# Mamba step sizes: the logarithm of softplus through a sigmoid, with two quadratic factors instead of four

## The chip, the cores and the metric

The kernel runs as one program on one core of a Trainium2 chip. The metric is the device time of one execution in microseconds. A core has five engines that run their own instruction streams: TensorE (PE) for matmuls, VectorE (DVE), ScalarE (ACT), GpSimd (POOL) and SyncE (SP), which here issues the DMAs. Each engine executes its own stream in order, and semaphores order the streams among each other.

## The reference, cut to what matters

The whole computation is a stack of a two-layer Mamba block, a routed attention, a second attention with relative positions and a mixture of experts, on 2 sequences of 1024 tokens with 128 channels. The change touches only the step size `delta` of the two Mamba layers and the sign of `A`:

```python
dt, Bm, Cm = jnp.split(dBC, [DT_RANK, DT_RANK + D_STATE], axis=-1)
delta = jax.nn.softplus(jnp.einsum('blr,er->ble', dt, Wdt) + bdt)
A = -jnp.exp(A_log)
deltaA = jnp.exp(delta[..., None] * A)
BX = (delta * xc)[..., None] * Bm[:, :, None, :]
hs = jax.lax.associative_scan(_scan_op, (deltaA, BX), axis=1)[1]
```

There are 256 inner channels and 16 states. Softplus of v is max(v, 0) + log(1 + exp(-|v|)).

## The kernel before

`mamba_layer` (L232) runs once for each of the two layers. Channels lie on the 128 partitions and tokens along the free dimension. The 256 channels are two halves m, the 2 sequences are b, and a unit u = 2b + m is a tile of 128 channels by 1024 tokens; a layer has four units. A chunk is 512 tokens, one PSUM bank; a unit in PSUM takes two banks, `DL[u]` and the next.

The order is written out by hand, as one stream for each engine, with semaphores. Around the change it is this. ACT finishes the Silus of x and z (`silu_of_x`, L555). TensorE makes `dbc`, that is dt, B and C, for sequence 0 and then for sequence 1 (`make_dbc`, L419), and ACT copies it out of PSUM (`copy_dbc`, L560). TensorE then multiplies dt by `Wdt` for each unit (`make_delta`, L428). From the second copy of a sequence, SP stores the B rows to DRAM, POOL splits the C rows into bfloat16 parts (L364, L367), SP gathers these parts, and after that SP loads B rows, each spread over 128 partitions, into a ring of four (L344).

The step sizes come in these steps for each unit. VectorE writes max(v + bias, 0) from PSUM into `du` (`positive`, L671). ACT writes |v + bias| into `flat` (L585) and exp of its negative over it (L588). The logarithm is log(1 + e) = e times a polynomial of degree 8 in e, written as four quadratic factors of the form (slope e + shift)^2 + constant. For each factor ACT writes the Square, with a per-partition bias column from `log_shifts`, over the unit's PSUM banks (L602), and VectorE adds the constant and multiplies the running product by it (L693). `factor_order` interleaves the two units of a pair: units 0 and 1 go through all their factors, then units 2 and 3. Last, VectorE adds `du` to the product, which gives `delta` (L700). In the four streams, ACT does both copies of sequence 1's `dbc` after the first Square of unit 1 (k = 2), and the exponentials of units 2 and 3 when pair 0 is through; VectorE does `positive(2)` and `positive(3)` ahead of its product number k = 6 of 16.

The decay rates `rate` are exp(A_log), written by ACT before the first Abs (L576), and negated by VectorE ahead of its first product (L682). `neg` counts the two.

Behind the step sizes come 64 steps g, one for each unit and state. POOL multiplies delta by x (L375) and the result by the B row (L390, `drive`); ACT makes the decay exp(rate * delta) in PSUM (`decays`, L620); VectorE runs the scan over 1024 tokens (L710) and weighs half of its result by C (L719); TensorE turns the other half (L481), ACT scales it (L630), and TensorE sums both in PSUM (L493, L496) on top of a first sum with `Dp` (`start_sum`, L503). ACT copies the turned C columns (L607) after it has waited for `neg` to reach 2 and before the first decay. TensorE makes those columns (L464) when the last product of unit 0 is done.

An activation function belongs to a table of ACT; where the next function is in another table, the program has an ACT_TABLE_LOAD ahead of it, recorded with the line of the instruction behind it.

Of the kernel before, what the change touches and what calls it, by code (L numbers as in the profile page):

```python
# [3 lines left out]

# [3 lines left out]
ALU = mybir.AluOpType  # L8
ACT = mybir.ActivationFunctionType
AX = mybir.AxisListType  # L10

P = 128
NB = 2
SEQ = 1024
# [7 lines left out]
NH2 = ED // P  # L22
NS = 16
# [192 lines left out]
                                         op0=ALU.mult, op1=ALU.mult).then_inc(normed, 1)  # L216


def log1p_factors(degree=8):


    import numpy as np
    f = lambda e: np.log1p(e) / e
    poly = np.polynomial.chebyshev.Chebyshev.interpolate(f, degree, domain=[0, 1])\
        .convert(kind=np.polynomial.Polynomial, domain=[-1, 1], window=[-1, 1])
    s = poly.coef[-1] ** (1 / degree)
    roots = [z for z in poly.roots() if z.imag > 0]
    assert len(roots) == degree // 2
    return float(s), [(float(-s * z.real), float((s * z.imag) ** 2)) for z in roots]


def mamba_layer(nc, core, T, A, L, b_dram):  # L232

    h, ps = T["hT"], T["ps"]
    n = f"m{L}_"
    with ExitStack() as st:
        def sb(name, shape, dt=F32):
            return core.sb(st, n + name, shape, dt)

        def sem(name):  # L240
            return core.sem(n + name)
# [10 lines left out]
        chan = sb("chan", [P, NH2, NCONV + 3 + NS])  # L252
        TAP, CB, BDT, DP, AL = 0, NCONV, NCONV + 1, NCONV + 2, NCONV + 3
        rate = sb("rate", [P, NH2, NS])
# [3 lines left out]
        delta = sb("delta", [P, NH2, TOK])  # L258
        du = sb("du", [P, NH2, TOK])
        flat = sb("flat", [P, NB * NH2 * SEQ])  # L260
# [13 lines left out]
        turned = sb("turned", [P, 2, CH])  # L274
        table = sb("table", [P, 1])
        slope, factors = log1p_factors()
        shifts = sb("log_shifts", [P, len(factors)])


        factor_order = [(2 * len(factors) * p + 2 * i + j, 2 * p + j, i)  # L280
# [1 line left out]
        DL = (4, 2, 0, 6)  # L282
# [5 lines left out]
        small = sem("small")  # L288
        neg = sem("neg")
        dbc_ready, dt_copied, split_step = sem("dbc"), sem("dt"), sem("split")  # L290
        b_stored, c_stacked = [sem(f"bstored{b}") for b in range(NB)], [sem(f"cstacked{b}") for b in range(NB)]
        dl_ready, ab_ready, ex_ready = (sem(x) for x in ("dl", "abs", "exp"))
        row_loaded = [sem(f"row{i}") for i in range(RING)]
        c_spread, ct_ready, ct_copied = sem("cspread"), sem("ctready"), sem("ctcopied")
        h_turned, h_scaled = sem("hturned"), sem("hscaled")
# [8 lines left out]
        def place(g):  # L304

            u, n = divmod(g, NS)
            b, m = divmod(u, NH2)
            return b, n, m
# [37 lines left out]
        @block.gpsimd  # L346
        def _(pool):
            for m in range(NH2):
                pool.memset(wx[:, m, RK + NS:RK + 2 * NS], 0.0).then_inc(wx_zero, 1)
            pool.wait_ge(loaded, 112)  # L350
            for m in range(NH2):
                pool.tensor_scalar(diag_d[:, m, :], T["ident"][:, :], chan[:, m, DP:DP + 1], None, ALU.mult)\
                    .then_inc(small, 1)
            for i, (shift, _) in enumerate(factors):
                pool.memset(shifts[:, i:i + 1], shift).then_inc(small, 1)
            pool.wait_ge(small, NH2 + len(factors))
            for b in range(NB):
                own = dbc[CROW, b * SEQ:b * SEQ + CH]
                pool.wait_ge(dt_copied, 2 * b + 2)
                for k in range(NPART):  # L360
                    p = parts[CROW, k, b, :]
                    if k or b:
                        pool.wait_ge(split_step, 5 * b + 2 * k)
                    pool.tensor_copy(p, own).then_inc(split_step, 1)  # L364
                    if k < NPART - 1:
                        pool.wait_ge(split_step, 5 * b + 2 * k + 1)
                        pool.tensor_tensor(own, own, p, ALU.subtract).then_inc(split_step, 1)  # L367

            pool.wait_ge(split_step, 5 * NB)

            def input_step(b, m):

                t = slice(b * SEQ, (b + 1) * SEQ)
                pool.wait_ge(delta_ready, NH2 * b + m + 1)
                pool.tensor_tensor(du[:, m, t], delta[:, m, t], xs[:, m, t], ALU.mult).then_inc(du_ready, 1)  # L375

            input_step(0, 0)
            input_step(0, 1)
            for g in range(G):
                b, n, m = place(g)  # L380
                if g in (NS // 2, NS + NS // 2):
                    input_step(1, g // NS)
                if n == 0:
                    pool.wait_ge(du_ready, NH2 * b + m + 1)
                pool.wait_ge(row_loaded[g % RING], 16 * (g // RING + 1))
                if g < RING:
                    pool.wait_ge(delta_ready, g + 1)
                else:
                    pool.wait_ge(scanned, g - RING + 1)
                pool.tensor_tensor(drive[:, g % RING, :], du[:, m, b * SEQ:(b + 1) * SEQ], brow[:, g % RING, :], ALU.mult)\  # L390
                    .then_inc(drive_ready, 1)
# [135 lines left out]
        def _(act):  # L527
# [23 lines left out]
            def silu_of_x(b, m):  # L551

                t = slice(b * SEQ, (b + 1) * SEQ)
                act.wait_ge(conv_done, NH2 * b + m + 1)
                act.activation(xs[:, m, t], xs[:, m, t], ACT.Silu, bias=chan[:, m, CB:CB + 1]).then_inc(xs_ready, 1)  # L555

            def copy_dbc(c, bank):

                act.wait_ge(dbc_ready, c + 1)
                act.activation(dbc[:, chunk(c)], ps[0:ROWS, bank, :], ACT.Copy).then_inc(dt_copied, 1)  # L560
# [12 lines left out]
            silu_of_x(1, 0)  # L573
            silu_of_z(3, 0)
            silu_of_x(1, 1)
            act.activation(rate[:, :, :], chan[:, :, AL:AL + NS], ACT.Exp).then_inc(neg, 1)  # L576
            act.wait_ge(small, NH2 + len(factors))

            def exponential(u):

                q = slice(u * SEQ, (u + 1) * SEQ)
                bank = DL[u]
                act.wait_ge(dl_ready, u + 1)
                act.wait_ge(vmax, u + 1)
                act.activation(flat[:, q].rearrange("p (a t) -> p a t", a=2), ps[:, bank:bank + 2, :], ACT.Abs,  # L585
                               bias=chan[:, u % NH2, BDT:BDT + 1]).then_inc(ab_ready, 1)
                act.wait_ge(ab_ready, u + 1)
                act.activation(flat[:, q], flat[:, q], ACT.Exp, scale=-1.0).then_inc(ex_ready, 1)  # L588

            for k, u, i in factor_order:  # L590
                if k < 2:
                    exponential(k)
                if k == 2:
                    copy_dbc(2, 6)
                    copy_dbc(3, 7)
                if k == 2 * len(factors):
                    exponential(2)
                    exponential(3)
                act.wait_ge(ex_ready, u + 1)
                if i:  # L600
                    act.wait_ge(log_step, k - 1)
                act.activation(ps[:, DL[u]:DL[u] + 2, :], flat[:, u * SEQ:(u + 1) * SEQ].rearrange("p (a t) -> p a t", a=2),  # L602
                               ACT.Square, scale=slope, bias=shifts[:, i:i + 1]).then_inc(sq_ready, 1)
            act.wait_ge(neg, 2)

# [36 lines left out]
        def _(dve):  # L642
# [35 lines left out]
            convolve(1, 1, 6)  # L678
            positive(0)
            positive(1)  # L680
            dve.wait_ge(neg, 1)
            dve.tensor_scalar(rate[:, :, :], rate[:, :, :], -1.0, None, ALU.mult).then_inc(neg, 1)  # L682
            for k, u, i in factor_order:
                if k == 2 * len(factors) - 2:
                    positive(2)
                    positive(3)
                b, m = divmod(u, NH2)
                t = slice(b * SEQ, (b + 1) * SEQ)
                q = slice(u * SEQ, (u + 1) * SEQ)
                dve.wait_ge(sq_ready, k + 1)  # L690
                if i:
                    dve.wait_ge(log_step, k - 1)
                dve.scalar_tensor_tensor(out=flat2[:, q], in0=ps[:, DL[u]:DL[u] + 2, :].rearrange("p a t -> p (a t)"),  # L693
                                         scalar=factors[i][1], in1=flat2[:, q] if i else flat[:, q],
                                         op0=ALU.add, op1=ALU.mult).then_inc(log_step, 1)
                if i == len(factors) - 1 and u % 2:
                    for v in (u - 1, u):
                        dve.wait_ge(log_step, k + v - u + 1)
                        q = slice(v * SEQ, (v + 1) * SEQ)
                        dve.tensor_tensor(delta[:, v % 2, t], flat2[:, q], du[:, v % 2, t], ALU.add).then_inc(delta_ready, 1)  # L700

            def scan(g):

# [1565 lines left out]
```

## Time and profile before

| | |
|---|---|
| median of 3 runs | 1618.63 us |
| the three runs | 1607.94, 1618.63, 1621.93 us |
| the profiled run, its own time | 1614.94 us |
| its span | 1613.2 us |
| busy: PE, DVE, ACT, POOL | 1384.2, 1097.4, 964.7, 610.8 us |
| mean granted TensorE clock | 0.92 of full |
| step sizes of layer 0 and layer 1 | about 62 to 97 us and 318 to 353 us |
| scan steps of layer 0 and layer 1 | about 97 to 279 us and 353 to 535 us |

Times in the rows are counted from the start of the span. Busy is the time in which an engine had an instruction under way; register, branch and semaphore instructions and DMA issues do not count. In a timeline, neighbouring instructions of the same kind are merged into one row, with the count behind the x, and the brackets tell how long the engine was idle before it and what ended that. "PEclk" is the granted TensorE clock as a share of full speed.

### The profile page before, as it was taken

What the parts mean: (1) busy time and instruction counts of PE and PEld (TensorE: products, weight loads), DVE (VectorE), ACT (ScalarE), POOL (GpSimd) and SP (SyncE); (2) the same over time, 40 slices, a digit from 0 to 9 for tenths busy, and PEclk for the clock granted to TensorE, in tenths of its full rate; (3) what the DMA queues carried; (4) which work ended last, traced back from release to release, by engine and by line L of the source; (5) the groups of instructions that cost most, each with busy time, mean ns of one, the idle gap of its engine ahead of it and who ended that gap; (6) DMA issues with size and microseconds to landing.
All of it is one profiled execution on the core that took longest, in us unless ns stands there. A gap on an engine that the chain in (4) does not pass through costs nothing. (4 is left out here: it accounts for less than half of the span.)

```text
span 1613.2 us, 23787 instructions
## 1 busy us (share of the span) xinstructions
PE 1384.2 (86%) x7959; PEld 784.7 (49%) x7959; DVE 1097.4 (68%) x1952; ACT 964.7 (60%) x1785; POOL 610.8 (38%) x526
## 2 busy tenths in 40 slices
PE   6768889859888849989988379999999999998597
PEld 4334444324444525455546135554555544545496
DVE  1799999589999545555545377776777776771333
ACT  3877776687777335444535346665666666654253
POOL 1288885169888020000003243333333333320263
PEclk8879999969999889999997569998999999998699
DMA  2055552035554010000001566665566655630564
GB/s 60 11 178 182 196 190 84 17 120 197 183 185 154 1 30 1 1 1 1 1 1 71 177 206 190 193 185 168 186 198 184 187 180 172 190 97 1 149 212 148
DMA packets 121861, 197.18 MB, mean 122 GB/s; under 512 B 16180, under 2 KB 91170, under 8 KB 121613
## 3 DMA queue, kind: packets, MB, share of 16 engines
q1 hardware_dynamic: 120077, 192.57, 37.2%
q0 software_dynamic: 1664, 3.09, 0.9%
q8 instruction: 65, 1.06, 0.3%
q14 instruction: 55, 0.45, 0.1%
HBM read 152.93 MB, written 42.30 MB: 121 GB/s over the span
## 5 line engine op out<-in xcount | busy, mean ns | idle before, releaser
L1677 ACT ACTIVATE l_probT<-ps 128x1024 f32<-128x1024 f32 x256 | 260.5, 1020 | 105.6 <-PE ps L1570 104.3
L390 POOL TENSOR_TENSOR m_flat<-m_du,m_brow 128x1024 f32<-128x1024 f32 x128 | 302.3, 2373 | 47.8 <-DVE m_hs L710 44.2
L710 DVE TENSOR_TENSOR_SCAN m_hs<-ps,m_flat 128x1024 f32<-128x1024 f32 x128 | 291.0, 2275 | 0.0
L1480 POOL TENSOR_TENSOR l_band<-l_band,l_rel 128x512 f32<-128x512 f32 x64 | 67.0, 1047 | 346.6 <-DMA l_band<-rel_rows 346.6
L1716 DVE TENSOR_REDUCE l_seen<-ps 128x1 f32<-128x128 f32 (+2 forms) x192 | 119.6, 623 | 105.3 <-PE ps L1541 105.3
L620 ACT ACTIVATE ps<-m_delta,m_rate 128x1024 f32<-128x1024 f32 x128 | 143.2, 1120 | 78.8 <-DVE m_hs L710 78.1
L1718 DVE TENSOR_REDUCE l_seen<-ps 128x1 f32<-128x768 f32 (+2 forms) x192 | 118.5, 617 | 53.4 <-POOL l_band L1485 28.0
L630 ACT ACTIVATE m_turned<-ps,m_c_cols 128x128 f32<-128x128 f32 x512 | 143.9, 362 | 13.6 <-PE ps L481 13.1
L493 PE MATMUL ps<-m_work,ident 128*128 128x512 f32 x256 | 145.7, 651 | 0.0
L1581 PE MATMUL ps<-l_probT,l_vhead 128*32 128x512 f32 x1024 | 138.1, 612 | 5.1 <-ACT l_probT L1677 1.3
L1722 DVE CUSTOM_DVE_ANT_0 l_junk<-ps,l_band 128x384 f32<-128x384 f32 (+1 forms) x256 | 131.6, 514 | 0.0
L1541 PE MATMUL ps<-l_kl,l_qs 75*128 75x512 bf16 (+3 forms) x384 | 110.1, 342 | 16.4 <-DMA l_kr<-qk_parts 16.0
L1133 DVE TENSOR_REDUCE a_nmax<-ps 128x1 f32<-128x1024 f32 x64 | 75.4, 1219 | 68.6 <-PE ps L1006 68.6
L1570 PE MATMUL ps<-ident,l_band 128*128 128x128 f32 x704 | 121.9, 277 | 0.0
L1655 ACT ACTIVATE l_rel<-ps 128x257 f32<-128x257 f32 x256 | 95.5, 381 | 34.3 <-PE ps L1519 19.6
L481 PE MATMUL ps<-ident,m_hs 128*128 128x128 f32 x512 | 84.6, 289 | 36.1 <-DVE m_hs L710 32.8
L1565 PE MATMUL ps<-l_qs,l_kl 78*128 78x512 bf16 (+3 forms) x384 | 106.8, 333 | 8.8 <-DMA l_qs<-l_nrow 8.8
L1036 ACT ACTIVATE a_probT<-ps 128x512 f32<-128x512 f32 x64 | 38.2, 597 | 120.7 <-PE ps L938 120.7
L1570 PEld LDWEIGHTS ps<-ident,l_band 128*128 128x128 f32 x704 | 91.7, 143 | 26.8 <-issue 2.0
L1207 POOL MEMSET p_consts<- 1x3072 bf16 x1 | 2.6, 2647 | 253.5 <-POOLq L160 253.5
L496 PEld LDWEIGHTS ps<-ident,m_turned 128*128 128x128 f32 x512 | 64.8, 142 | 68.9 <-issue 67.2
L1541 PE MATMUL ps<-l_kr,l_qs 75*128 75x256 bf16 (+3 forms) x320 | 90.5, 333 | 0.0
(285 smaller groups left out, 2585.0 us busy)
## 6 DMA issues: line engine op xcount, KB each, us to landing
m_brow<-b_rows SPq DMA_DIRECT2D x128, 512.0 KB, 3.7
l_band<-rel_rows SPq DMA_DIRECT2D x64, 768.0 KB, 5.6
rel_rows<-l_rel SPq DMA_DIRECT2D x64, 514.0 KB, 6.2
e_w<-in_w SPq DMA_DIRECT2D x23, 512.0 KB, 4.8
qk_parts<-p_part SPq DMA_DIRECT2D x9, 512.0 KB, 2.7
l_qs<-qk_parts SPq DMA_DIRECT2D x96, 48.0 KB
l_kl<-qk_parts SPq DMA_DIRECT2D x96, 48.0 KB
l_kr<-qk_parts SPq DMA_DIRECT2D x96, 48.0 KB
```

The lines of the kernel that those rows point to most:

```text
L390: pool.tensor_tensor(drive[:, g % RING, :], du[:, m, b * SEQ:(b + 1) * SEQ], brow[:, g % RING, :], ALU.mult)\
L493: pe.matmul(ps[:, 0, :], T["ident"][:, :], prod[:, g % RING, :], start=False, stop=False, skip_group_check=True)
L620: act.activation(ps[:, pair:pair + 2, :], delta[:, m, b * SEQ:(b + 1) * SEQ].rearrange("p (a t) -> p a t", a=2), ACT.Exp, scale=rate[:, m, ...
L630: ins = act.activation(turned[:, g % 2, k * P:(k + 1) * P], ps[:, HT, k * P:(k + 1) * P], ACT.Copy, scale=c_cols[:, b, k, n:n + 1])
L710: dve.tensor_tensor_scan(hs[:, g % 3, :], ps[:, pair:pair + 2, :].rearrange("p a t -> p (a t)"), drive[:, g % RING, :], 0.0, ALU.mult, ALU ...
L1541: mm = pe.matmul(ps[:, bank + c, x0 - lo:x1 - lo], stack[Q_][0:KPOS, g % NQ, t * P:(t + 1) * P], stack[a][0:KPOS, g % NSL, x0:x1], start=f ...
L1570: mm = pe.matmul(ps[:, bank + i // 4, (i % 4) * P:(i % 4 + 1) * P], band[:, s4, i, blk * P:(blk + 1) * P], ident[:, :], start=False, stop= ...
L1581: mm = pe.matmul(ps[own:own + VW, 6, :], vhead[:, s2, t, :], probT[:, t % NPB, c * CH:(c + 1) * CH], start=(t < 2), stop=(t >= NT_B - 2))
L1677: act.activation(probT[:, t % NPB, :].rearrange("p (c t) -> p c t", t=CH), ps[:, bank:bank + 2, :], ACT.Exp)\
L1716: dve.tensor_reduce(seen[:, 1, t:t + 1], s1[:, 0:lo], AX.X, ALU.max)
L1718: dve.tensor_reduce(seen[:, 2, t:t + 1], s1[:, hi:SEQ], AX.X, ALU.max)
L1722: dve.tensor_tensor_reduce(junk[:, 0:hi - lo], s1[:, lo:hi], band[:, s4, t, off:off + hi - lo], 1.0, LOWEST, ALU.add, ALU.max, seen[:, 0, ...
```

## The change

`log1p_factors` now fits another function. With s = sigmoid(-|v| - ln 2) = e / (e + 2), where e = exp(-|v|), the logarithm is log(1 + e) = 2 artanh(s), which is s times a polynomial in w = s^2. The polynomial has degree 4 in w, over 0 to 1/9, so there are two quadratic factors. ACT computes Abs, then the Sigmoid with the bias -ln 2 (a new column of `log_shifts`, written by POOL), then w as a Square into `delta`, which is free at that time. The Squares of the factors read w from `delta`; the running product starts from s in `flat`.

The exponential of the rates moves behind the exponentials of units 2 and 3 in ACT's stream, and a one-column Sigmoid stands where it stood. The negation of the rates moves behind all products and additions in VectorE's stream. `positive(2)` and `positive(3)` stand ahead of VectorE's product number k = 3 of 8, the second factor of unit 1. The copies of `dbc` still stand at k = 2 in ACT's stream.

```diff
-def log1p_factors(degree=8):
+def log1p_factors(degree=4):
-    f = lambda e: np.log1p(e) / e
-    poly = np.polynomial.chebyshev.Chebyshev.interpolate(f, degree, domain=[0, 1])\
+    f = lambda w: 2 * np.arctanh(np.sqrt(w)) / np.sqrt(w)
+    poly = np.polynomial.chebyshev.Chebyshev.interpolate(f, degree, domain=[0, 1 / 9])\
...
-        shifts = sb("log_shifts", [P, len(factors)])
+        shifts = sb("log_shifts", [P, len(factors) + 1])
+        LN2 = slice(len(factors), len(factors) + 1)
...
-            pool.wait_ge(small, NH2 + len(factors))
+            pool.memset(shifts[:, LN2], -math.log(2.0)).then_inc(small, 1)
+            pool.wait_ge(small, NH2 + len(factors) + 1)
...
-            act.activation(rate[:, :, :], chan[:, :, AL:AL + NS], ACT.Exp).then_inc(neg, 1)
-            act.wait_ge(small, NH2 + len(factors))
+            act.activation(table[:, :], T["eps"][:, :], ACT.Sigmoid)
+            act.wait_ge(small, NH2 + len(factors) + 1)
 
             def exponential(u):
 
                 q = slice(u * SEQ, (u + 1) * SEQ)
+                b, m = divmod(u, NH2)
                 bank = DL[u]
                 act.wait_ge(dl_ready, u + 1)
                 act.wait_ge(vmax, u + 1)
                 act.activation(flat[:, q].rearrange("p (a t) -> p a t", a=2), ps[:, bank:bank + 2, :], ACT.Abs,
                                bias=chan[:, u % NH2, BDT:BDT + 1]).then_inc(ab_ready, 1)
                 act.wait_ge(ab_ready, u + 1)
-                act.activation(flat[:, q], flat[:, q], ACT.Exp, scale=-1.0).then_inc(ex_ready, 1)
+                act.activation(flat[:, q], flat[:, q], ACT.Sigmoid, scale=-1.0, bias=shifts[:, LN2]).then_inc(ex_ready, 1)
+                act.wait_ge(ex_ready, u + 1)
+                act.activation(delta[:, m, b * SEQ:(b + 1) * SEQ], flat[:, q], ACT.Square).then_inc(w_ready, 1)
...
                 if k == 2 * len(factors):
                     exponential(2)
                     exponential(3)
-                act.wait_ge(ex_ready, u + 1)
+                    act.activation(rate[:, :, :], chan[:, :, AL:AL + NS], ACT.Exp).then_inc(neg, 1)
+                b, m = divmod(u, NH2)
+                act.wait_ge(w_ready, u + 1)
                 if i:
                     act.wait_ge(log_step, k - 1)
-                act.activation(ps[:, DL[u]:DL[u] + 2, :], flat[:, u * SEQ:(u + 1) * SEQ].rearrange("p (a t) -> p a t", a=2),
+                act.activation(ps[:, DL[u]:DL[u] + 2, :], delta[:, m, b * SEQ:(b + 1) * SEQ].rearrange("p (a t) -> p a t", a=2),
                                ACT.Square, scale=slope, bias=shifts[:, i:i + 1]).then_inc(sq_ready, 1)
...
             positive(0)
             positive(1)
-            dve.wait_ge(neg, 1)
-            dve.tensor_scalar(rate[:, :, :], rate[:, :, :], -1.0, None, ALU.mult).then_inc(neg, 1)
             for k, u, i in factor_order:
-                if k == 2 * len(factors) - 2:
+                if k == 2 * len(factors) - 1:
                     positive(2)
                     positive(3)
...
                         dve.tensor_tensor(delta[:, v % 2, t], flat2[:, q], du[:, v % 2, t], ALU.add).then_inc(delta_ready, 1)
+
+            dve.wait_ge(neg, 1)
+            dve.tensor_scalar(rate[:, :, :], rate[:, :, :], -1.0, None, ALU.mult).then_inc(neg, 1)
```

## Rows read from the trace of the kernel before

**Rows 1.** The page, its first line.
```profile
span 1613.2 us, 23787 instructions
```

**Rows 2.** Stretches: length, busy time of each engine (instructions), clock, DMA share, GB/s.
```profile
62.00:97.00 35.00, 19.06 (x43) 8.75 (x41) 28.52 (x26) 31.78 (x32) 17.83 (x13) 0.67 0.29 93
318.00:353.00 35.00, 19.25 (x43) 8.90 (x41) 28.34 (x26) 31.96 (x33) 17.81 (x14) 0.67 0.29 93
97.00:279.00 182.00, 161.83 (x706) 86.48 (x706) 180.86 (x131) 137.20 (x317) 149.90 (x64) 0.98 0.49 168
```

**Rows 3.** Tile `flat`, 62 to 97 us: ns min/median/max, first and last start.
```profile
L602 ACT ACTIVATE ps<-m_flat,m_log_shifts x16: 1099/1118/1119, 66.7 to 92.2; 128x1024 f32<-128x1024 f32 x16
L693 DVE SCALAR_TENSOR_TENSOR m_flat<-ps,m_flat x16: 1212/1216/1226, 67.9 to 93.3; 128x1024 f32<-128x1024 f32 x16
L588 ACT ACTIVATE m_flat<-m_flat x4: 1056/1056/1057, 65.6 to 82.5; 128x1024 f32<-128x1024 f32 x4
```

**Rows 4.** Timeline of ACT, layer 0: start, duration, instruction.
```profile
61.88 1.16 ACT L555 ACTIVATE m_xs<-m_xs,m_chan 128x1024 f32<-128x1024 f32 x1
...
64.35 0.23 ACT L576 ACTIVATE m_rate<-m_chan 128x32 f32<-128x32 f32 x1
64.48 1.10 ACT L585 ACTIVATE m_flat<-ps,m_chan 128x1024 f32<-128x1024 f32 x1
...
71.02 1.06 ACT L560 ACTIVATE m_brow<-ps 112x512 f32<-112x512 f32 x2
...
79.24 1.11 ACT L585 ACTIVATE m_flat<-ps,m_chan 128x1024 f32<-128x1024 f32 x1
...
93.22 0.26 ACT L607 ACTIVATE m_c_cols<-ps 128x128 f32<-128x128 f32 x1
93.56 2.15 ACT L620 ACTIVATE ps<-m_delta,m_rate 128x1024 f32<-128x1024 f32 x2
```

**Rows 5.** Timeline of VectorE, layer 0.
```profile
63.02 1.28 DVE L671 TENSOR_SCALAR m_du<-ps,m_chan 128x1024 f32<-128x1024 f32 x1 [1.61 <-PE ps L428]
...
65.94 0.17 DVE L682 TENSOR_SCALAR m_rate<-m_rate 128x32 f32<-128x32 f32 x1
...
77.87 2.47 DVE L671 TENSOR_SCALAR m_du<-ps,m_chan 128x1024 f32<-128x1024 f32 x2
...
84.78 9.76 DVE L693 SCALAR_TENSOR_TENSOR m_flat<-ps,m_flat 128x1024 f32<-128x1024 f32 x8
94.46 2.35 DVE L700 TENSOR_TENSOR m_delta<-m_flat,m_du 128x1024 f32<-128x1024 f32 x2
96.73 4.46 DVE L710 TENSOR_TENSOR_SCAN m_hs<-ps,m_flat 128x1024 f32<-128x1024 f32 x2
```

**Rows 6.** TensorE: timeline of layer 0, and line L428 in both layers.
```profile
61.00 3.70 PE L428 MATMUL ps<-m_brow,m_wdt 64*128 64x512 f32 x8
...
72.14 5.64 PE L428 MATMUL ps<-m_brow,m_wdt 64*128 64x512 f32 x8 [3.82 <-ACT m_brow L560]
...
93.47 3.78 PE L503 MATMUL ps<-m_xs,m_diag_d 128*128 128x512 f32 x4 [8.29 <-DVE m_flat L693]
...
L428 PE MATMUL ps<-m_brow,m_wdt x32: 589/590/1058, 61.0 to 333.1; 64*128 64x512 f32 x32
```

**Rows 7.** Stretches of L428 alone: PE and PE load busy, clock, DMA.
```profile
72.14:73.74 1.60, 1.60 (x4) 0.85 (x5) 1.00 0.25 41
73.74:77.78 4.04, 4.04 (x5) 1.00 (x3) 0.50 0.00 1
```

**Rows 8.** Timelines of POOL and of SP's queue, layer 0.
```profile
83.88 5.52 POOL L375 TENSOR_TENSOR m_du<-m_delta,m_xs 128x1024 f32<-128x1024 f32 x2 [7.30 <-DVE m_delta L700]
...
78.48 27.81 SPq L344 DMA_DIRECT2D m_brow<-b_rows  x10
```

**Rows 9.** Groups of ACT from 1500 us: count, busy us, mean ns, idle before.
```profile
L2053 ACT ACTIVATE e_hx<-ps 128x128 f32<-128x128 f32 x23 | 6.1, 265 | 6.7 <-PE ps L1970 6.7
...
L2035 ACT ACT_TABLE_LOAD x1 | 1.3, 1283 | 0.0
```

More of the change, by code:

```diff
@@ L1 @@
 from contextlib import ExitStack
+import math
 import concourse.bass as bass
@@ L291, in mamba_layer @@
         b_stored, c_stacked = [sem(f"bstored{b}") for b in range(NB)], [sem(f"cstacked{b}") for b in range(NB)]
-        dl_ready, ab_ready, ex_ready = (sem(x) for x in ("dl", "abs", "exp"))
+        dl_ready, ab_ready, ex_ready, w_ready = (sem(x) for x in ("dl", "abs", "exp", "wsq"))
         row_loaded = [sem(f"row{i}") for i in range(RING)]
```

## The prediction

> **What bounds the kernel now.** I read the page first: a span of 1613.2 us [rows 1], in a run that took 1614.94 us, 3.7 us under the median of 1618.63 of the three other runs. Then the table of stretches. The change touches one stretch of each Mamba layer, from 62 to 97 us and from 318 to 353 us; the two rows agree within 0.2 us on every engine [rows 2], so I work out layer 0 and double it. What follows, the scan of 64 steps, has VectorE (DVE) busy 180.9 of 182 us: it starts when the stretch ends and does not shorten. So only one number matters: when scan(0) starts, now 96.73 us [rows 5].
>
> Inside the stretch ScalarE (ACT) and VectorE hand each other tiles. The reader is to see two regimes. Until 79 us VectorE has gaps: its first step sizes wait for ACT's chain Abs, Exp, Square. From 84.78 us it runs eight factor products without a gap in 9.76 us, then the two additions from 94.46, then scan(0) [rows 5]. There VectorE is the bound. Between the two stands a third engine: unit 2 and 3's matmuls on TensorE (PE) run from 72.14 to 77.78 and wait for ACT's two copies at 71.02 [rows 4, 6]; `positive(2)`, `positive(3)` and ACT's Abs at 79.24 follow them.
>
> **The parts, priced.**
>
> *Removed.* Two factors of four: 8 Squares on ACT (1118 ns) and 8 products on VectorE (1216 ns) in each layer [rows 3]. VectorE's 9.7 us a layer would be 19.5 us in both layers if all of it lay on the path.
>
> *First sigmoid.* ACT's table load (1.28 us, as the experts' load [rows 9]) and the rate exponential at 64.35 are replaced by a load for Sigmoid and a one-column activation. Abs(0) stays at 64.48 [rows 4]. Had Sigmoid lain in Silu's table, Abs(0) could start only 0.15 us earlier, as `positive(0)` ends at 64.30 [rows 5]: priced 0.
>
> *Ahead of the copies.* In units 0 and 1, Exp (1056 ns) becomes a Sigmoid with a bias operand; the nearest row, SBUF to SBUF with a bias, is the Silu's 1.16 [rows 3, 4]. That is 0.09 each. The new Square of the sigmoid is SBUF to SBUF without a bias operand: the Exp's 1.06 plus 0.03 of hand-over. Together 2 x 1.18 = 2.4 us, and none of it is covered: ACT is in order, and the copies start at 73.4 instead of 71.02. SP's store of the B rows, the splitting on POOL and SP's row loads, from 78.48 now, move 2.4 us with them. The first product with a B row starts on POOL when the two at 83.88 are through (5.52 us), at 89.4 [rows 8], so the loads keep 8 us of slack.
>
> *TensorE behind the copies.* Its matmuls start 1.12 us after the first copy, so at 74.5. Eight records took 3.70 us at the start of the stretch and 5.64 here [rows 6]. The stretches say why: the granted clock was 1.00 up to 73.74 and 0.50 (1.2 GHz) after it [rows 7], following 3.8 us in which TensorE stood idle. In the new kernel it stands idle 2.4 us longer, so I take all eight at the lower level: 3.70 less the last one's 0.59 over seven is 0.44 between records, doubled 0.89, the last one 1.06 [rows 6]. Unit 2 is ready at 74.5 + 3 x 0.89 + 1.06 = 78.2, unit 3 at 81.8.
>
> *VectorE blocked behind it.* `positive(2)` and `positive(3)` (1.28 each [rows 5]) now stand ahead of the last product of unit 1, and VectorE executes in order: 78.25 to 79.5, then a wait for unit 3, 81.85 to 83.1. The last product and unit 0's and 1's additions, ready much earlier, come behind: they end at 86.5, against 84.8 now, when pair 1 begins. POOL's two products with x, and the two with B behind them, come 1.7 us later; if these cost what those do, both scans' inputs are there at 96.6. They are wanted at 98 and 100: priced 0.
>
> *Units 2 and 3 on ACT.* Abs(2) after `positive(2)`: 79.55; with 1.10, 1.15 and 1.06 and three hand-overs it ends at 82.9. Abs(3) waits for `positive(3)` until 83.15 and its chain ends at 86.5. Then comes the moved rate exponential with its own load, 1.31 from one activation to the next and 0.13 to the one behind, 1.44 us [rows 4]: it is on the path now, since the first Square of pair 1 stands behind it. That Square runs 87.95 to 89.1.
>
> *Pair 1's products.* Four instead of eight, back to back as now (1.22 each, plus 0.1 for two steps on ACT's answer): 89.1 to 94.1. The additions (2.35) end at 96.35.
>
> *The moved negation.* It was covered; now it follows the additions (0.17 [rows 5], 0.15 with the overlap), and ACT waits for it before copying the C columns and before the first decay. Copy to decay is 0.34 (93.22 to 93.56) and the decay 1.12 [rows 4]. Both used to run beside the products. So scan(0) starts at 96.35 + 0.15 + 0.03 + 0.34 + 1.12 = 98.0. The second decay ends before scan(1). TensorE's opening sum, 3.78 us from 93.47 now [rows 6], can start near 92.9 and stays covered.
>
> **Sum.** 98.0 - 96.73 = +1.3 us a layer, +2.5 in both, on the profiled run: 1617.4. The removed 9.7 us a layer pays for 2.4 us ahead of the copies, TensorE's slower clock, 1.4 for the table load and 1.6 for the uncovered tail, and much of it was never on the path.
>
> *A rule against it.* Between the end of the Silu (63.04) and the rate exponential (64.35) lie 1.31 us [rows 4], of which the load itself is 1.28 [rows 9]: there is no further stall. The Trainium skill, "ScalarE: Activation LUTs", section "What ACT_TABLE_LOAD costs", gives each switch a drain of 1380 ns besides the load, 2.66 us in all. By it the added load would cost 2.8 us more over two layers, 1620.1; this trace contradicts it where it can be read.
>
> **Bounds.** Low: the clock stays at 1.00 for units 2 and 3 and Sigmoid and Exp share a table. The first makes unit 2 ready at 76.4; `positive(2)` then starts behind the product that ends at 76.7, and scan(0) comes 1.8 us earlier (-0.5 a layer); the second takes away 1.3 us (zero a layer alone); both give -1.8 a layer, 1611.3. High: each load stalls a second time for its own length, +1.28 a layer, 1620.
>
> **Rivals.**
> 1. *The removed products all count.* If VectorE were the bound from 68 us on, 9.7 us a layer would go: 1595.5, 1.2% faster. For it: eight products without a gap. Against: only four of them fall away there (4.9 us), and the other four lie ahead of a moment that TensorE and ACT set. 4%.
> 2. *Small gain, by clock or table,* as in the bounds: 1611 to 1615. Against the clock: it had fallen after a shorter idle time. Against a shared table: the Sigmoid of the experts has a load of its own when Exp's table was the last [rows 9]. 12%.
> 3. *More table loads, slower.* In this trace Abs runs only in Exp's table. If it were missing from Sigmoid's, each exponential would need a load for Abs and one for Sigmoid: eight a layer, of which seven are on ACT's path (the one before Abs(2) hides in the wait for TensorE). 7 x 1.31 + 1.3 = 10.5 a layer: 1635.9, 1.3% slower. It passes 1% from six such loads a layer. For it: no row here shows Abs beside Sigmoid. Against: Copy runs in Sigmoid's table without a load [rows 9]. The Trainium skill, same page, section "Table sets: the hidden batching unit", says that cheap functions, abs among them, stand in every set; by that rule this rival falls, and the row on Copy agrees. 3%.
> 4. *A load stalls twice,* the mechanism of the skill's drain: 1620. No row shows it. 3%.
>
> **Numbers.** The forecast (+2.5, between 0 and +3) has 78%. 1% is 16.2 us, about what a measurement of this kernel can tell from no change. Only rivals 1 and 3 leave it: faster 0.04, slower 0.03, same 0.93. The profiled run and the three others average 1615.9; with 2.5 that is 1618, which I take, as the sum on the profiled run alone (1617.4) and on the median (1621.1) lie at either side. The same kernel ran from 1607.94 to 1621.93; moved by 2.5 and opened for the small-gain case below that is 1609 to 1625. Rivals 1 and 3 stay outside.
>
> **What would show it.** In the profile after: the copies at 73.4; unit 2's and 3's matmuls in about 7.3 us at a granted clock of 0.50; a gap of some 2 us on VectorE between `positive(2)` and `positive(3)`; two loads in each layer's stretch, the second just ahead of pair 1's Squares; four products there in some 5 us; VectorE idle about 1.5 us between the negation and scan(0); scan(0) at 98.0 and a later stage as long as now. I am wrong if scan(0) stands before 96, if there are more than two loads a layer in the stretch, or if the matmuls run at the full clock.

## The result, and the profile after

Over 20 runs of each, the changed kernel takes 1621.84 us (median, 1615.89 to 1629.05) and the kernel before 1613.22 us (1602.98 to 1621.93). The ratio is 1.0058, with a 95% interval from 1.0041 to 1.0075: it is slower by 9.4 us (6.6 to 12.1). The three runs shown before the prediction lay high, with a median of 1618.63; 1621.84 us is inside the range of 1609 to 1625, but the forecast was +2.5 us and the change cost nearly four times that.

The profiled run took 1618.82 us. First the page of the changed kernel, then its stretches cut exactly from the first table load of a layer's step sizes to scan(0); columns as in [rows 2].

```profile
span 1617.1 us, 23733 instructions
```

```profile
62.30:100.80 38.50, 20.31 (x41) 8.97 (x39) 23.00 (x17) 27.09 (x29) 20.50 (x13) 0.64 0.27 91
323.30:361.80 38.50, 19.42 (x40) 8.74 (x38) 22.56 (x17) 27.11 (x29) 20.11 (x13) 0.66 0.28 89
```

Cut in the same way, the stretch was this before.

```profile
63.05:96.73 33.68, 17.74 (x40) 8.23 (x38) 28.22 (x26) 30.74 (x31) 16.63 (x12) 0.66 0.30 97
319.24:352.91 33.67, 17.92 (x40) 8.34 (x38) 28.22 (x25) 30.74 (x31) 16.63 (x12) 0.66 0.30 97
```

VectorE is busy for 5.2 to 5.7 us less in it and ScalarE for 3.6 us less, and it is longer by 4.85 us, in both layers alike. Twice that is 9.7 us, which agrees with the 9.4 of the result. The eight products that are gone were 9.7 us of VectorE's work: that it is busy only 5.2 to 5.7 us less is a first sign of what follows, since time in which an instruction under way waits counts as busy. The two spans differ by only 3.9 us because of other stages: from the last scan of layer 1 to the end passed 1081.7 us before and 1076.5 after, and between 1075.2 and 1088.2 in the twelve profiles of this study, in no order that follows the edits. So below I read the interval from the first table load of the step sizes to scan(0), called the stretch, and not the time of a single run.

Timeline of VectorE of the changed kernel, layer 0, against [rows 5]. On the old trace's clock these times are 0.74 us early, as the first table load is at 62.31 instead of 63.05.

```profile
77.55 1.28 DVE L679 TENSOR_SCALAR m_du<-ps,m_chan 128x1024 f32<-128x1024 f32 x1 [1.61 <-PE ps L431]
80.96 1.28 DVE L679 TENSOR_SCALAR m_du<-ps,m_chan 128x1024 f32<-128x1024 f32 x1 [2.13 <-PE ps L431]
...
88.31 4.83 DVE L699 SCALAR_TENSOR_TENSOR m_flat<-ps,m_flat 128x1024 f32<-128x1024 f32 x4 [2.66 <-ACT ps L610]
93.05 3.94 DVE L706 TENSOR_TENSOR m_delta<-m_flat,m_du 128x1024 f32<-128x1024 f32 x2
96.92 2.31 DVE L709 TENSOR_SCALAR m_rate<-m_rate 128x32 f32<-128x32 f32 x1
100.84 4.47 DVE L719 TENSOR_TENSOR_SCAN m_hs<-ps,m_flat 128x1024 f32<-128x1024 f32 x2 [1.61 <-ACT ps L628]
```

The four products take 4.83 us, as forecast. Then come two rows that [rows 5] do not have: pair 1's two additions take 3.94 us instead of 2.35, and the negation of 32 columns takes 2.31 us instead of 0.17. The tile views of the additions and of the rates tell that one addition of four is long, and that both layers' negations are.

```profile
L706 DVE TENSOR_TENSOR m_delta<-m_flat,m_du x4: 1211/1218/2805, 83.3 to 95.8; 128x1024 f32<-128x1024 f32 x4
```

```profile
L709 DVE TENSOR_SCALAR m_rate<-m_rate x2: 2310/2310/2310, 96.9 to 357.9; 128x32 f32<-128x32 f32 x2
```

GpSimd's timeline of the same time shows what runs beside them, against [rows 8].

```profile
84.66 5.50 POOL L378 TENSOR_TENSOR m_du<-m_delta,m_xs 128x1024 f32<-128x1024 f32 x2 [6.50 <-DVE m_delta L706]
90.11 4.66 POOL L393 TENSOR_TENSOR m_flat<-m_du,m_brow 128x1024 f32<-128x1024 f32 x2
96.00 5.49 POOL L393 TENSOR_TENSOR m_flat<-m_du,m_brow 128x1024 f32<-128x1024 f32 x2 [1.23 <-DVE m_delta L706]
```

The second product with a B row ends at 94.77. The first addition, due at 93.05, ends 1.09 us behind that, at 95.86. The third product starts at 96.00. The negation, due at 96.92, ends at 99.23, which is where a GpSimd product of 3.19 us that started at 96.00 ends. Before the change the second product with a B row ended at 89.35 + 4.67 = 94.02:

```profile
89.35 4.67 POOL L390 TENSOR_TENSOR m_flat<-m_du,m_brow 128x1024 f32<-128x1024 f32 x2
```

The additions began at 94.46, just after it, and the negation stood at 65.94, when GpSimd was idle.

ScalarE's timeline of the changed kernel, against [rows 4], has the other terms.

```profile
62.31 1.28 ACT L579 ACT_TABLE_LOAD   x1
...
72.62 1.06 ACT L563 ACTIVATE m_brow<-ps 112x512 f32<-112x512 f32 x2
...
78.93 1.11 ACT L589 ACTIVATE m_flat<-ps,m_chan 128x1024 f32<-128x1024 f32 x1 [3.20 <-DVE m_du L679]
...
85.74 1.28 ACT L605 ACT_TABLE_LOAD   x1
87.04 0.23 ACT L605 ACTIVATE m_rate<-m_chan 128x32 f32<-128x32 f32 x1
87.17 2.14 ACT L610 ACTIVATE ps<-m_delta,m_log_shifts 128x1024 f32<-128x1024 f32 x2
...
99.26 0.28 ACT L615 ACTIVATE m_c_cols<-ps 128x128 f32<-128x128 f32 x1 [7.38 <-DVE m_rate L709]
99.62 2.15 ACT L628 ACTIVATE ps<-m_delta,m_rate 128x1024 f32<-128x1024 f32 x2
```

ScalarE is idle for 7.4 us ahead of the C columns, and what it waits for is the negation. TensorE, against [rows 6, 7], then the stretch around its matmuls with their clock:

```profile
73.73 7.19 PE L431 MATMUL ps<-m_brow,m_wdt 64*128 64x512 f32 x8 [6.16 <-ACT m_brow L563]
```

```profile
73.70:81.00 7.30, 7.19 (x8) 2.50 (x8) 0.50 0.08 16
```

### The profile page after: what moved, and what is told of

It reads as the page before. It is cut to its first block and busy times, and to the rows that moved or that the text cites. A ratio compares the mean times of both kernels' runs of the same rounds, so it can differ in the third digit from the quotient of the medians.

```text
span 1617.1 us, 23733 instructions
## 1 busy us (share of the span) xinstructions
PE 1375.8 (85%) x7959; PEld 779.1 (48%) x7959; DVE 1089.3 (67%) x1936; ACT 959.9 (59%) x1781; POOL 611.3 (38%) x524
## 5 line engine op out<-in xcount | busy, mean ns | idle before, releaser
L484 PEld LDWEIGHTS ps<-ident,m_hs 128*128 128x128 f32 x512 | 56.5, 144 | 73.2 <-DVE m_hs L719 58.1
```

Of the source, the lines that this page charges most:

```text
L484: mm = pe.transpose(ps[:, HT, k * P:(k + 1) * P], hs[:, g % 3, CH + k * P:CH + (k + 1) * P], T["ident"][:, :])
```

## The experiments

The theory: an operation of VectorE that reads its inputs from SBUF waits while GpSimd is inside one of its products, and the change moved two such waits onto the path, by moving the negation and by ending pair 1's products earlier. Rival A: these operations are slow at this place in themselves, because they follow a run of VectorE work or because of the B rows' DMA traffic. Rival B: the added table load is dearer than its row. Every stretch below is from layer 0; layer 1's agrees within 0.02 us, in one kernel within 0.13. Where no ratio is given, the kernel ran once, and its time decides nothing, for the reason given above. In the order below these times are 1620.75, 1616.26, 1613.61 and 1625.78 us (the kernel before beside them: 1617.33), 1601.86 (no single run beside it; the kernel before has a median of 1611.37 over 27 runs), and 1616.03 and 1607.41 (beside 1616.00).

**The negation on ScalarE.** Edit of the changed kernel:

```diff
                     act.activation(rate[:, :, :], chan[:, :, AL:AL + NS], ACT.Exp).then_inc(neg, 1)
+                    act.wait_ge(neg, 1)
+                    act.activation(rate[:, :, :], rate[:, :, :], ACT.Copy, scale=-1.0).then_inc(neg, 1)
...
-            dve.wait_ge(neg, 1)
-            dve.tensor_scalar(rate[:, :, :], rate[:, :, :], -1.0, None, ALU.mult).then_inc(neg, 1)
```

> The changed kernel with the negation of the rates done by ScalarE, right behind the rates' exponential, and none on VectorE. Measure: time from the stretch's first table load to scan(0), 33.7 us before the change and 38.5 after it, in both layers. Theory (VectorE's operations with their inputs in SBUF wait while GpSimd runs its product): the negation's 2.31 us and the 1.61 us behind it go, the first addition of pair 1 still takes 2.8 us; some 0.2 us more on ScalarE: 34.6 to 34.9. Rival A (the long wait belongs to the end of the additions, whoever comes next on VectorE pays it): scan(0) stands 2.1 us behind the additions, 36.8. Rival B (the added table load is what costs): no change from 38.5 but the 1.6 us of tail, 36.9.

The stretch was 34.62 us (60.88 to 95.50). VectorE's timeline has the additions and then scan(0) with nothing in between:

```profile
91.88 3.69 DVE L708 TENSOR_TENSOR m_delta<-m_flat,m_du 128x1024 f32<-128x1024 f32 x2
95.50 4.46 DVE L718 TENSOR_TENSOR_SCAN m_hs<-ps,m_flat 128x1024 f32<-128x1024 f32 x2
```

The scan, which has one input in PSUM, comes without any stall behind the additions, so the negation's wait did not belong to the end of the additions, and the table load, still there, is not what cost. The additions stay stretched, the first at 2.56 us. Its one run was slower than that of the kernel before by 3.4 us all the same: its last part was 1088.2 us, the longest of all, which hides the stretch in the time.

**GpSimd held.** Edit of the changed kernel, in GpSimd's loop over the steps:

```diff
+                if g == 1:
+                    pool.wait_ge(neg, 2)
```

> The changed kernel, in which GpSimd starts its second product with a B row only when the rates are negated, so that it is idle during pair 1's additions and the negation. Nothing else moves. Theory: the first addition of pair 1 takes 1.21 us instead of 2.81, the negation 0.17 instead of 2.31; scan(0) comes 3.7 us earlier, 34.8 us behind the first table load, and the second product is ready before scan(1). Rival A (both are slow in themselves at this place, after a run of VectorE work, or for the DMA traffic of the B rows): the durations stay at 2.8 and 2.3, the interval at 38.5 or above.

The stretch was 34.79 us (63.12 to 97.91). VectorE, then GpSimd:

```profile
93.85 2.35 DVE L708 TENSOR_TENSOR m_delta<-m_flat,m_du 128x1024 f32<-128x1024 f32 x2
96.12 0.18 DVE L711 TENSOR_SCALAR m_rate<-m_rate 128x32 f32<-128x32 f32 x1
```

```profile
90.92 2.36 POOL L395 TENSOR_TENSOR m_flat<-m_du,m_brow 128x1024 f32<-128x1024 f32 x1
96.38 13.90 POOL L395 TENSOR_TENSOR m_flat<-m_du,m_brow 128x1024 f32<-128x1024 f32 x6 [3.10 <-DVE m_rate L711]
```

Nothing of VectorE was touched, only GpSimd kept still, and the additions start 30.73 us behind the first table load, where they started at 30.74 in the changed kernel. Both stretched parts are back, the additions at 2.35 us and the negation at 0.18. This is the run that decides against rival A.

**The negation in VectorE's idle time.** Edit: the negation stands in front of pair 1's first product.

```diff
+                if k == 2 * len(factors):
+                    dve.wait_ge(neg, 1)
+                    dve.tensor_scalar(rate[:, :, :], rate[:, :, :], -1.0, None, ALU.mult).then_inc(neg, 1)
...
-            dve.wait_ge(neg, 1)
-            dve.tensor_scalar(rate[:, :, :], rate[:, :, :], -1.0, None, ALU.mult).then_inc(neg, 1)
```

> The changed kernel with VectorE's negation ahead of pair 1's first product, where VectorE is idle and waits for ScalarE, while GpSimd is in its second product of delta and x. Theory: the negation waits for that product's end, so it takes 2 to 3 us instead of 0.17 and holds up pair 1's first product by some 2 us; the additions then start when GpSimd's two B-row products are through, or nearly, and take 1.2 us each; interval 35.1 us. Rival A (slow only behind the additions): 0.17 us, the first product is not held up, interval 33.1 to 34.7.

The stretch was 34.61 us (60.47 to 95.08), and the negation took 0.58 us. That is a miss of the theory's 35.1 and of its 2 to 3 us, and the stretch lies where rival A had it. VectorE, then GpSimd:

```profile
85.46 0.58 DVE L695 TENSOR_SCALAR m_rate<-m_rate 128x32 f32<-128x32 f32 x1 [1.65 <-ACT m_rate L605]
...
91.21 3.95 DVE L709 TENSOR_TENSOR m_delta<-m_flat,m_du 128x1024 f32<-128x1024 f32 x2
```

```profile
82.81 5.50 POOL L378 TENSOR_TENSOR m_du<-m_delta,m_xs 128x1024 f32<-128x1024 f32 x2 [6.50 <-DVE m_delta L709]
```

I had taken GpSimd to be in its second product by then. The first of the two takes 3.19 us, since it starts under VectorE's addition, and so ends at 86.0: the negation was due at 85.5 and ends at 86.04. It took 0.58 us, not rival A's 0.17, and ended with the remainder of a product, which fits the theory, but my figure for it was wrong. It held up nothing, as pair 1's first product waited for ScalarE anyway; that product then started on time and the additions met GpSimd's second B-row product again (3.95 us, where I had expected 1.2 each). Taken by itself this run does not decide between the two.

**Only the moves of the rates, with four factors.** Edit of the kernel before:

```diff
-            act.activation(rate[:, :, :], chan[:, :, AL:AL + NS], ACT.Exp).then_inc(neg, 1)
             act.wait_ge(small, NH2 + len(factors))
...
                     exponential(3)
+                    act.activation(rate[:, :, :], chan[:, :, AL:AL + NS], ACT.Exp).then_inc(neg, 1)
...
-            dve.wait_ge(neg, 1)
-            dve.tensor_scalar(rate[:, :, :], rate[:, :, :], -1.0, None, ALU.mult).then_inc(neg, 1)
             for k, u, i in factor_order:
...
+            dve.wait_ge(neg, 1)
+            dve.tensor_scalar(rate[:, :, :], rate[:, :, :], -1.0, None, ALU.mult).then_inc(neg, 1)
```

> The kernel before the change, four factors, with only the moves of the rates: their exponential behind the exponentials of units 2 and 3, the negation behind all additions. Theory: no addition is stretched (the first starts after GpSimd's second B-row product has ended, as before the change), the negation takes 2 to 3 us, and 1.6 us of copy and decay follow uncovered: interval 37.5 to 37.9 instead of 33.7. Rival A' (the sigmoid version's data or its reuse of delta makes the negation slow): negation 0.17 us, interval 35.4.

```profile
95.47 2.35 DVE L698 TENSOR_TENSOR m_delta<-m_flat,m_du 128x1024 f32<-128x1024 f32 x2
97.74 2.32 DVE L701 TENSOR_SCALAR m_rate<-m_rate 128x32 f32<-128x32 f32 x1
101.67 4.47 DVE L711 TENSOR_TENSOR_SCAN m_hs<-ps,m_flat 128x1024 f32<-128x1024 f32 x2 [1.61 <-ACT ps L620]
```

Additions unstretched, negation 2.32 us, tail 1.61 us, all as the theory has it and with no sigmoid anywhere: between the additions and scan(0) there are now 3.9 us (97.74 to 101.67), where there was nothing. From the first table load to scan(0) it is 36.66 us, below the expected 37.5 to 37.9, but here that load comes later. Counted from the end of the last Silu it took 39.2 us, against 33.7 before the change: 5.5 us more, of which 1.6 lie ahead of pair 1's products. ScalarE's timeline tells why:

```profile
63.88 1.11 ACT L584 ACTIVATE m_flat<-ps,m_chan 128x1024 f32<-128x1024 f32 x1 [1.39 <-DVE m_du L671]
65.01 1.28 ACT L587 ACT_TABLE_LOAD   x1
```

Without an exponential ahead of it, Abs(0) runs in Silu's table, waits 1.39 us for `positive(0)`, and the load comes behind it, uncovered. This also bears on my rival 3: Abs is in Silu's table too.

**Both repairs: negation on ScalarE, GpSimd held.** Edit: that of the first experiment, and in GpSimd's loop:

```diff
+                if g == 1:
+                    pool.wait_ge(delta_ready, NB * NH2)
```

> The changed kernel with both repairs of the wait between VectorE and GpSimd: negation on ScalarE, and GpSimd's second B-row product held until all four deltas are written. Theory: additions 2.35 us, scan(0) right behind them, 33.3 us behind the first table load (after the change 38.5, before it 33.7); the second scan may wait 0.3 us for the held product. So the change as written loses its whole 4.9 us a layer to this wait and to the uncovered decay, and is worth -0.4 us a layer without them: ratio to the kernel before 0.999 to 1.000. Rival (something in later stages also became slower with the change): ratio 1.003 or more.

The stretch was 33.26 us (62.36 to 95.62), the second scan waited 0.31 us, and the ratio to the kernel before was 1.0009, interval 0.9989 to 1.003 (12 runs and 27). The stretch is as expected; the time cannot be told from that before the change. The upper end of the interval is +4.8 us, so a later stage that the change slows by more than some 5 us is ruled out, a smaller one is not.

**Early copies.** Edit on top of both repairs:

```diff
             for k, u, i in factor_order:
+                if k == 1:
+                    copy_dbc(2, 6)
+                    copy_dbc(3, 7)
                 if k < 2:
                     exponential(k)
-                if k == 2:
-                    copy_dbc(2, 6)
-                    copy_dbc(3, 7)
...
-                if k == 2 * len(factors) - 1:
+                if k == 1:
                     positive(2)
+                if k == 3:
                     positive(3)
```

> As the one with both repairs, and the two copies of sequence 1's dbc stand ahead of unit 1's Abs on ScalarE, positive(2) ahead of VectorE's second product, positive(3) ahead of its fourth. Theory (pair 1 waited for copies, TensorE at its lower clock and positive): TensorE's eight records start some 1.7 us after it went idle, at the granted clock 1.00, and take 3.7 us; ScalarE no longer waits for positive(2) (3.2 us now); scan(0) at 30.2 us behind the first table load. Rival (ScalarE's own work is the bound and the wait is only filled): 32 us or more.

The stretch was 30.24 us (62.64 to 92.88), 3.0 less. TensorE's timeline, then the stretch around its matmuls:

```profile
69.61 3.70 PE L433 MATMUL ps<-m_brow,m_wdt 64*128 64x512 f32 x8 [1.71 <-ACT m_brow L565]
```

```profile
69.60:73.40 3.80, 3.70 (x8) 1.42 (x8) 1.00 0.11 17
```

The same eight records that took 7.19 us at a granted clock of 0.50 (1.2 GHz), after 6.16 us of idle time, take 3.70 at 1.00 after 1.71 us of it. ScalarE's wait for `positive(2)`, 3.2 us, is gone. The edit moves the copies and `positive(2)` together, so the share of the clock in the 3.0 us is not shown.

**The rates' exponential behind the Squares.** Edit on top of early copies:

```diff
-                    act.activation(rate[:, :, :], chan[:, :, AL:AL + NS], ACT.Exp).then_inc(neg, 1)
-                    act.wait_ge(neg, 1)
-                    act.activation(rate[:, :, :], rate[:, :, :], ACT.Copy, scale=-1.0).then_inc(neg, 1)
...
+            act.activation(rate[:, :, :], chan[:, :, AL:AL + NS], ACT.Exp).then_inc(neg, 1)
+            act.wait_ge(neg, 1)
+            act.activation(rate[:, :, :], rate[:, :, :], ACT.Copy, scale=-1.0).then_inc(neg, 1)
             act.wait_ge(neg, 2)
```

> As the one with early copies, and the rates' exponential with its table load stands behind pair 1's last Square, beside VectorE's last product and additions. Theory: the load's 1.3 us and the two small activations leave the path but for a rest under 0.5 us, scan(0) at 29.0 to 29.5 us; over both layers 8.4 to 9.4 us less than before the change, ratio 0.994 to 0.995. Rival (a table load stalls ScalarE for its own length again behind pending work): scan(0) 1.3 us later, at 30.5.

```profile
85.85 1.28 ACT L613 ACT_TABLE_LOAD   x1
87.14 0.23 ACT L613 ACTIVATE m_rate<-m_chan 128x32 f32<-128x32 f32 x1
87.40 0.23 ACT L615 ACTIVATE m_rate<-m_rate 128x32 f32<-128x32 f32 x1
87.67 0.28 ACT L619 ACTIVATE m_c_cols<-ps 128x128 f32<-128x128 f32 x1
88.03 2.15 ACT L632 ACTIVATE ps<-m_delta,m_rate 128x1024 f32<-128x1024 f32 x2
```

The stretch was 28.43 us (60.84 to 89.27), better than my 29.0 to 29.5, and scan(0) follows the additions directly: load, exponential, negation, columns and first decay fit beside VectorE's work. The ratio to the kernel before is 0.9955, interval 0.9933 to 0.9977 (10 runs and 27): 7.3 us faster than before the change (3.7 to 10.8); the stretches give 10.5, less 0.3 us a layer by which the second scan waits for the held product. It is faster than the kernel before, and so also than the changed one, and its stretch is the shortest of all.

**The same step without the early copies.** Edit: both repairs and the rates' exponential behind the Squares.

> The change with both repairs (negation on ScalarE, second B-row product held) and the rates' exponential, with its table load and negation, behind pair 1's last Square; the copies of dbc and the positives stay where the change has them. Theory: the 1.7 us that load, exponential and negation take ahead of pair 1's first Square leave the path, as they did with early copies, and lie beside VectorE's last product and additions: scan(0) 31.5 us behind the first table load, against 33.3 with both repairs alone. Rival (the gain of the last step came from the early copies' order alone): 33.0 or more.

The stretch was 32.31 us (62.93 to 95.24): 0.95 of the 1.8 us expected. Pair 1's additions say where the rest is:

```profile
90.75 2.35 POOL L395 TENSOR_TENSOR m_flat<-m_du,m_brow 128x1024 f32<-128x1024 f32 x1
```

```profile
92.13 3.19 DVE L710 TENSOR_TENSOR m_delta<-m_flat,m_du 128x1024 f32<-128x1024 f32 x2
```

The additions moved up until they met GpSimd's first B-row product, which the hold does not cover and which ends at 93.10, and gave back 0.84 us. It is the changed kernel's fault in small: here too the first addition (2.05 us) ends 1.08 us behind the end of the product, as it did by 1.09 in the changed kernel.

**Early copies alone, nothing repaired.** Edit: that of "early copies" on the changed kernel.

> The changed kernel with early copies and early positives alone: the negation stays on VectorE behind the additions and GpSimd's second B-row product is not held. Theory (only overlap with a GpSimd product stretches VectorE): pair 1's additions begin 0.2 us after GpSimd's second B-row product has ended, so they take 1.2 us each, unlike in the changed kernel; the negation meets GpSimd's third and takes over 2 us, and 1.6 us of tail follow: scan(0) at 33.9 us. Rival (the stretch comes with the place in the program): 2.8 us for the first addition and 35.5 us.

```profile
88.56 2.35 DVE L707 TENSOR_TENSOR m_delta<-m_flat,m_du 128x1024 f32<-128x1024 f32 x2
90.83 2.32 DVE L710 TENSOR_SCALAR m_rate<-m_rate 128x32 f32<-128x32 f32 x1
```

The stretch was 33.92 us (60.84 to 94.76), as expected: the additions come 0.26 us behind GpSimd's product and are whole, the negation meets the next one.

**Early copies with four factors.** Edit: the same moves on the kernel before, with `positive(2)` ahead of product 1 and `positive(3)` ahead of product 3.

> The kernel before the change, four factors, with the same early copies and the same places of positive(2) and positive(3). Theory: with four factors VectorE's products are the bound from 72 us on and ScalarE reaches pair 1 no earlier, so scan(0) stays at 33.3 to 33.8 us behind the first table load and the ratio is 1.000 within 0.2%: the room for the early copies comes from the two factors that the change removes. Rival (the early copies are worth the same to either kernel): scan(0) at 30 to 31 us, ratio 0.996.

A miss: the stretch was 34.73 us (59.99 to 94.72), 1.05 more than before, and the ratio 1.0038, interval 1.0021 to 1.0055. The rival's 3 us did not appear, but the run does not answer what early copies alone are worth to this kernel, since my order of the positives harms it: they hold up products whose answers ScalarE's Squares wait for, Abs(2) comes 17.5 us behind the first load instead of 16.2, and VectorE then waits 1.73 us ahead of pair 1. The two stretches explain 2.0 us of the 6.1 in the ratio (3.4 to 8.9); where the rest is stays open.

## Why the prediction was wrong

**What failed.** Two terms, both of VectorE against GpSimd. In "Pair 1's products" I priced the additions at 2.35 us, and in "The moved negation" the negation at 0.17, both from [rows 5]. There the negation and the first addition ran while GpSimd stood idle, and the second addition had begun before GpSimd's next product did. In the new order the first addition and the negation come up while GpSimd is inside a product. The addition cost 1.59 us more (2805 against 1211 ns) and the negation 2.14 more (2.31 against 0.17): 3.7 us together. My 98.0 for scan(0) is 97.3 on this trace's clock, and it came at 100.84, 3.6 us later; so the two explain all of it, and the other terms together were some 0.1 us too high. Holding GpSimd still brought both durations back without another edit, so the cause is shown. The stretch of that kernel, 34.79 us, is 1.1 us longer than before the change, where my sum, which has no such waits, says 1.3.

I had checked GpSimd's timing only for whether its products would be late for the scans, not for what it would be doing when VectorE's operations ran. A clue stood in the rows I had: [rows 8] have two equal products that take 5.52 us together, where the next two take 4.67.

The Trainium skill states the rule, on the page "SBUF — State Buffer", section "Who interferes with whom": VectorE and GpSimd share a pair of ports as an exclusive lock held for a whole instruction, and a VectorE instruction takes part when both inputs are in SBUF and the GpSimd instruction reads SBUF, or when it runs in a two-port mode, as `tensor_scalar` from SBUF to SBUF can. The traces agree: the addition (two SBUF inputs) and the negation wait up to 2.1 us (in which mode the negation ran, no row shows), while the factor products, with one input in PSUM, kept 1.21 to 1.23 us beside GpSimd's products.

**What held.** The copies were forecast at 73.4 - 0.74 = 72.7 and came at 72.62. The eight matmul records were forecast in 7.3 us at a clock of 0.50 and took 7.19. VectorE's wait between the positives was forecast at some 2 us and was 2.13. ScalarE's first Square of pair 1 came at 87.17, forecast 87.2. The four products took 4.83 us, the tail from the negation's end to scan(0) 1.61. There were two table loads in the stretch.

**The rivals.** "The removed products all count" fell, as argued. "Small gain by clock" fell in the changed kernel, where the clock was 0.50. With the early copies it was 1.00 and ScalarE's wait was gone, together 3.0 us a layer; the clock alone was not tested. "More table loads" fell, with two loads in the stretch and Abs, Square and Copy running in Sigmoid's table without another. "A load stalls twice" fell too: between load and exponential lie 0.02 us, and moving the load, the exponential and the negation off the path gave 1.81 us, of which the load is 1.28 and the two small activations, started 0.26 and 0.14 us ahead of what follows them, most of the rest: there is no room for another 1.28. The slower side that came true stood in none of my cases.

**The numbers.** The four times that I set out from averaged 1615.9 us, 2.6 above the median of twenty, and the median of the three among them lay 5.4 above it. My level of 1618 therefore stood 4.8 us over the later level, of which only 2.5 were the forecast. That the time fell into the range, which was as wide as the scatter of single runs, is luck: the change itself was mis-sized nearly fourfold.

## What to carry to other kernels

When an operation of VectorE moves, look at what GpSimd executes at its new time, and not only at the dependencies: a 0.17 us operation behind a 2.4 us product costs 2.3 us, and it counts in full when the start of a long loop waits for it. A shorter chain can be slower because it ends earlier, inside another engine's instruction. And where the time of a whole run scatters by 10 us, an interval between two events around the edit, read in both layers, showed in one profile what the time showed in twenty runs.

## What else the runs showed

In the kernel with only the rates moved, the same eight records came after 5.06 us of idle time on TensorE and took 7.19 us, all at a granted clock of 0.50; after 3.8 us, before the change, the first of them still ran at 1.00 [rows 6, 7]. Waits also go the other way: GpSimd's first product with x is released while VectorE is in the second addition of pair 0, and takes 3.19 to 3.21 us instead of 2.35, in both layers of every kernel here.
